# Identity matmuls in TensorE's waits of a two-layer attention and expert kernel

## Chip, cores and metric

The kernel runs on one core of a Trainium2 chip. The metric is the time on the device of one execution, in microseconds (us). Five engines work side by side and meet at semaphores: TensorE (PE, matrix products, with its weight loads as PEld), VectorE (DVE), ScalarE (ACT), GpSimd (POOL) and SyncE (SP), which here issues most transfers.

## What is computed

The input x has 32 sequences of 128 tokens with 128 features. Two layers follow, each with gated cross-attention to a context of the same shape (16 heads of 8 features) and a gated mixture of eight experts:

```python
x = x + tanh(g_xattn[0]) * attention0(layernorm(x), ctx)     # with biases and output weights
x = x + tanh(g_ffn[0])   * experts0(layernorm(x))            # 128 -> 256 -> 128
x = x + tanh(g_xattn[1]) * attention1(layernorm(x), ctx)     # no output weights
x = x + tanh(g_ffn[1])   * experts1(layernorm(x))            # 128 -> 512 -> 128
```

In experts0 each expert takes its T/E = 512 likeliest of the T = 4096 tokens, and a token goes to one expert:

```python
_, top_idx = jax.lax.top_k(pT, cap)
tok2exp = jnp.where(assigned, jnp.argmax(masked, axis=0), jnp.argmax(pT, axis=0))
h = gelu(xt @ W1[e]) @ W2[e];  out = out + gate[:, None] * h
```

In experts1 each token goes to its two likeliest experts, with their weights scaled to the sum one.

## The kernel before

Each engine has one program, written out by hand, and the order in it is the order of execution; `wait_ge` on semaphores is all that ties the engines together.

**Attention** works on 16 pairs of sequences in a software pipeline of slots (`pair_slots`): slot p does the last steps of older pairs and the first ones of younger pairs. p runs from -4 to 18 in layer 0 and from -4 to 20 in layer 1. In slot p, pair p+3 (`f`) is transposed, normalized (L865) and projected to keys and queries (L892, L894), pair p+2 (`r`) to values (L881), pair p+1 (`m`) has its scores for the maxima (L847, eight groups, in the banks `MB`, read by VectorE's L1218), pair p (`a`) and p-1 (`b`) their scores (L835, in the banks `ST`) and the sums of values (L970), pair p-2 (`z`) the output weights (L923, layer 0), pair p-3 (`y`) the transposition of its normalized rows (L908) and the router's logits (L934). Keys and queries go through memory (`spread`) and come back in another layout (SP, L456 and L457), so the scores of pair 0 in slot -1 wait for that. In slots -4 to -1 the pipeline fills and in slots from 16 on it empties; PE then has only a part of a slot's work. In layer 1, GpSimd gathers the results of the first expert layer in the filling slots (L614) and scatters rows to the experts' regions in the others (L627).

**Routing** of layer 0 follows its last slot: VectorE searches a threshold for each expert in 15 rounds, with one small product of PE in each (L993); `rank()` counts positions (L979, L980), VectorE writes the one-hot parts of the token list (L1508, L1513), PE multiplies them in four parts (L1005), VectorE turns the sum into the list (L1517) and then makes the tables of tiles (L1420). GpSimd's gathers wait for the list, PE's first tile for the tables. In layer 1 the routing is done group by group within the slots, and at the end only the order of the tiles is made (transposition at L1012, then L1015), before SP reads the tables and starts the loads of the tiles' rows (L502).

**Expert tiles**: 39 of 128 rows in layer 0 and 39 of 256 rows in layer 1. In one turn of its loop PE transposes tile i+1 (L1027), multiplies tile i by the first weights (L1035, hidden layer) and tile i-1 by the second ones (L1045). As that is the order in PE's program, the first hidden product stands behind the second tile's transposition. ScalarE takes the transposed rows (L790) and applies the gelu (L795, L801), VectorE copies the weights (L1542) and the results.

A helper `transpose` (L819) stands for all transpositions in the profile: L819 with the tile's name tells which.

Of the kernel before, what the change touches and what calls it, by code (L numbers as in the profile page):

```python
# [9 lines left out]
BF16 = mybir.dt.bfloat16  # L10
# [167 lines left out]
def program(nc, at, x_in, ctx_in, gates_in, wsq_in, wg_in, vec_in, w0_in, w1_in, const_in,  # L178
# [9 lines left out]
    with ExitStack() as ctx:  # L188
# [623 lines left out]
        @block.tensor  # L812
        def _(pe):
            pe.wait_ge(loaded, 16 * LOADS)
            nc.tensor.matmul(PO[:, 0:D], VEC[:, D + 2:D + 3].broadcast_to([P, P]), WSQ[:, 3, :], start=True,
                             stop=True).then_inc(bias_done, 1)

            def transpose(to, of, n=P):
                return nc.tensor.transpose(to, of, ident[0:n, 0:n])  # L819

            def attention_slot(layer):
                WQ, WK, WV = (WSQ[:, 4 * layer + k, :] for k in range(3))

                def slot(p, pair):
                    f, r, m, a, b, z, y = pair(3), pair(2), pair(1), pair(0), pair(-1), pair(-2), pair(-3)

                    def scores(x, i):
                        if x:
                            c, g = i // G, i % G
                            if i == 0:  # L830
                                pe.wait_ge(SHF[x.u], 32 * (x.h + 1))
                                if x.g == 0:
# [5 lines left out]
                                             start=True, stop=True).then_inc(s_banks, 1)  # L838

                    def scores_for_maxima(i):  # L840
                        if m:
                            c, g = i // G, i % G
                            if i == 0:
                                pe.wait_ge(SPREAD[m.u], 80 * (m.h + 1))
                            pe.wait_ge(m_read, before(8 * m.g + i - 1))
                            for j in range(J):
                                last = nc.tensor.matmul(MB[i % 2][:, j * P:(j + 1) * P],  # L847
                                                        QS[0:96, m.r, J * g + j, c * P:(c + 1) * P],
                                                        KS[0:96, m.r, g, c * P:(c + 1) * P], start=True, stop=True)
                            last.then_inc(m_banks, 1)  # L850
# [3 lines left out]
                    if a:  # L854
                        pe.wait_ge(m_read, 8 * a.g + 8)
                        pe.wait_ge(hl_done, r.g + 1 if r else PAIRS * (layer + 1))
                        transpose(PG[0:32, 256:256 + P], MX[:, a.u, :]).then_inc(m_t, 1)
                    if f:
                        pe.wait_ge(x_norm, f.g + 1)
                        if m:  # L860
# [40 lines left out]
                    scores_for_maxima(4)  # L901
                    if y:
                        pe.wait_ge(n_copied, y.g + 1)
                        if r:
# [24 lines left out]
                    if y:  # L929
                        if y.g == 0:  # L930
                            pe.wait_ge(rest_loaded, 16 * REST)
                        pe.wait_ge(n_kept, y.g + 1)
                        for c in range(2):
# [5 lines left out]
                    scores(a, 3)  # L939
                    if b:  # L940
                        pe.wait_ge(av_kept, b.g + 1)
                        if layer == 1:
# [40 lines left out]
            def expert_layer(layer):  # L983
                if layer == 0:
# [14 lines left out]
                    pe.wait_ge(mask_ready, ROUNDS + 5)  # L999
                    rank()  # L1000
                    pe.wait_ge(ids, 1)
                    for b in range(B):
                        if b in PARTS:
                            pe.wait_ge(positions, PARTS.index(b) + 1)
                        last = nc.tensor.matmul(PA[:, 0:BLOCKS], POS[:, b, :], IDS[:, b, :], start=(b == 0), stop=(b == B - 1))  # L1005
                    last.then_inc(listed, 1)
                else:
                    pe.wait_ge(g_mask, len(GROUPS) + 1)
                    nc.tensor.matmul(PG[:, 0:NEEDED * E].rearrange("p (k e) -> p k e", e=E), ONES[:, :], MASKG[:, :, 0, :], start=True,
                                     stop=True).then_inc(ranked, 1)  # L1010
                    pe.wait_ge(order_ready, 1)
                    transpose(PF[:, 0:P], ONE[:, 0:1].broadcast_to([P, P])).then_inc(order_t, 1)  # L1012
                    pe.wait_ge(order_ready, 2)
                    for k in range(4):
                        last = nc.tensor.matmul(PA[:, k * NTM:(k + 1) * NTM], VALUES[:, k:k + 1].broadcast_to([P, P]), PLACE[:, 0:NTM],  # L1015
                                                start=True, stop=True)
                    last.then_inc(ordered, 1)
                hid = HID[layer]
                M = hid // P
# [624 lines left out]
```

## Time and profile before

| | |
|---|---|
| Median of 3 runs | 762.02 us (761.8 to 762.91) |
| Profiled execution: its time / its span | 762.38 us / 760.5 us |
| Busy: PE, VectorE, ScalarE, GpSimd | 73%, 66%, 47%, 41% of the span |
| Matmul instructions | 5568 |
| Mean granted clock of TensorE | 0.854 of 2.4 GHz |
| Chain that ended last | PE 63%, VectorE 13%, issue 10%, ScalarE 6% |

The profile shows one execution. Its page cuts the span in 40 slices of 19 us and gives the busy share of each engine in tenths, and under them the clock that TensorE was granted, also in tenths (9 is all of it; 5 is half, 1.2 GHz). A timeline row has start, duration, engine, line, operation, out<-in, shapes and count; in brackets stand the idle time just before it and what ended it. A plain float32 product appears as two instructions each. A chain row has start, duration, engine and line of one piece of the chain of work that ended last.

### The profile page before, as it was taken

To read this page: it belongs to the slowest core of one execution; us is meant where nothing else is said; L and a number is where in the kernel's file an instruction comes from. 1 tells how busy PE (TensorE), PEld (TensorE's weight loads), DVE (VectorE), ACT (ScalarE), POOL (GpSimd) and SP (SyncE) were. 2 spreads that over 40 slices of the span, in tenths; PEclk is the share of its full clock that TensorE was granted. 3 is DMA by queue.
4 is the path that set the end of the run, shared out by engine and by line. 5 is a ranking of instruction groups with operands and counts; after the bars stand their busy time and mean duration, and the time that the engine had idled before them with its cause. 6 is when DMAs were issued, how large, how long until landed. Compare 5 with 4: busy or idle time off the path is not lost.

```text
span 760.5 us, 17337 instructions
## 1 busy us (share of the span) xinstructions
PE 557.0 (73%) x5568; PEld 445.6 (59%) x5568; DVE 503.5 (66%) x1617; ACT 355.2 (47%) x860; POOL 308.9 (41%) x431
## 2 busy tenths in 40 slices
PE   4789999998411178855878988977730699999992
PEld 2567777765300066743556766655420599998992
DVE  5889988875388824325879998976444155566653
ACT  2267777777331033321346765755520355554550
POOL 5413322212100165517642226554557145555553
PEclk9599999999655569985789999999755799999997
DMA  5344444430100023334544555331011122333343
GB/s 174 90 135 129 128 130 138 140 99 17 38 41 0 6 64 84 76 61 115 139 125 143 163 156 168 92 106 45 27 36 61 46 72 72 113 104 122 117 124 119
DMA packets 99863, 72.57 MB, mean 95 GB/s; under 512 B 13272, under 2 KB 93272, under 8 KB 99752
## 3 DMA queue, kind: packets, MB, share of 16 engines
q1 hardware_dynamic: 88496, 53.64, 24.3%
q0 software_dynamic: 6816, 14.10, 6.4%
q10 hardware_dynamic: 4464, 3.73, 1.7%
q8 instruction: 47, 0.77, 0.4%
q14 instruction: 40, 0.33, 0.1%
HBM read 42.14 MB, written 29.85 MB: 95 GB/s over the span
## 4 chain that ended last, share of the span: by engine, by line
PE 63%; DVE 13%; issue 10%; ACT 6%; DMA 3%; SPq 2%; POOL 2%; another core or an unknown queue 1%; POOLq 0%; ACTq 0%; DVEq 0%
PE bank L1045 13%; PE bank L1035 12%; PE bank L819 8%; PE bank L847 7%; PE bank L970 7%; PE bank L835 7%; PE bank L881 2%; ACT OT L759 2%; PE bank L892 2%; DVE PT L1449 2%; PE bank L894 2%; DVE MX L1218 2%; ACT XT_HL_WR L735 1%; PE bank L923 1%; PE bank L934 1%
## 5 line engine op out<-in xcount | busy, mean ns | idle before, releaser
L702 ACT ACTIVATE PT<-bank 128x512 f32<-128x512 f32 x256 | 152.2, 598 | 116.4 <-PE bank L835 103.8
L1218 DVE TENSOR_REDUCE MX<-bank 128x4 f32<-128x512 f32 x256 | 172.8, 682 | 37.4 <-PE bank L847 29.5
L847 PE MATMUL bank<-KS,QS_N 96*128 96x128 f16 x1024 | 107.8, 231 | 14.2 <-DVE MX L1218 7.9
L1045 PE MATMUL bank<-WALL,HT 128*128 x780 | 106.8, 285 | 15.0 <-ACT HT L795 7.7
L1045 PEld LDWEIGHTS bank<-WALL,HT 128*128 128x128 f32 x780 | 99.0, 197 | 24.7 <-issue 22.7
L662 POOL DMA_INDIRECT returned<-PT,META_ROW x78 | 80.4, 1031 | 79.7 <-DVE PT L1570 63.1
L1035 PE MATMUL bank<-XGT,XT_HL_WR 128*128 128x256 f32 (+1 forms) x468 | 103.6, 360 | 0.2
L847 PEld LDWEIGHTS bank<-KS,QS_N 96*128 96x128 f16 x1024 | 79.8, 105 | 40.2 <-issue 14.2
L835 PE MATMUL bank<-QS_N,KS 98*128 98x512 f16 x256 | 101.4, 402 | 1.3 <-DMA QS_N<-MH 0.6
L790 ACT ACTIVATE XGT<-bank 128x128 f32<-128x128 f32 (+1 forms) x78 | 25.9, 331 | 132.8 <-PE bank L819 109.3
L1035 PEld LDWEIGHTS bank<-XGT,XT_HL_WR 128*128 128x128 f32 x468 | 81.8, 204 | 7.5 <-issue 0.6
L627 POOL DMA_INDIRECT dispatched<-N,SLOT x64 | 63.3, 988 | 39.3 <-issue 15.5
L970 PE MATMUL bank<-PT,VA 128*32 128x128 f32 x2048 | 73.7, 286 | 0.5 <-issue 0.4
L801 ACT ACTIVATE HT<-bank,XT_HL_WR 128x256 f32<-128x256 f32 x156 | 63.0, 477 | 19.6 <-PE bank L1035 11.5
L649 POOL DMA_INDIRECT PT<-normed,LIST x39 | 37.3, 957 | 83.6 <-DVE LIST L1517 59.8
L970 PEld LDWEIGHTS bank<-PT,VA 128*32 128x32 f32 x2048 | 55.0, 114 | 20.4 <-issue 13.8
L598 POOL TENSOR_SCALAR MINUS<-MV_N 128x2 f32<-128x2 f32 x32 | 7.6, 238 | 135.0 <-DVE MV_N L1101 135.0
L1542 DVE COPY XT_HL_WR<-WALL 128x256 f32 (+1 forms) x78 | 29.9, 384 | 39.5 <-issue 25.5
L1567 DVE TENSOR_TENSOR PT<-bank,WALL 128x256 f32<-128x256 f32 x39 | 16.6, 425 | 45.4 <-PE bank L1045 43.2
L819 PE MATMUL bank<-CONST,PT 128*128 128x128 f32 x117 | 27.8, 293 | 23.2 <-DMA PT<-dispatched 10.4
L614 POOL DMA_INDIRECT HT<-returned,SLOT x32 | 31.5, 986 | 24.6 <-DMA returned<-PT 15.9
L819 PE MATMUL bank<-CONST,OT 128*128 128x128 f32 x128 | 23.2, 309 | 24.4 <-ACT OT L759 21.3
(234 smaller groups left out, 909.6 us busy)
## 6 DMA issues: line engine op xcount, KB each, us to landing
spread<-XT_HL_WR SPq DMA_DIRECT2D x96, 128.0 KB
QS_N<-spread SPq DMA_DIRECT2D x128, 48.0 KB
KS<-spread SPq DMA_DIRECT2D x32, 192.0 KB
PT<-dispatched SPq DMA_DIRECT2D x39, 132.0 KB
WALL<-in_w SPq DMA_DIRECT2D x8, 578.0 KB
CT<-in_ctx SPq DMA_DIRECT2D x32, 128.0 KB
returned<-PT SPq DMA_DIRECT2D x39, 64.0 KB
WALL<-in_w ACTq DMA_DIRECT2D x8, 256.0 KB, 2.8
```

The costliest lines, as they stand in the source:

```text
L627: pool.indirect_dma_start(xs[:, :], bass.IndirectOffsetOnAxis(ap=SLOT[:, k, b:b + 1], axis=0), N[:, b, :], None).then_inc(SCAT[d.s], 16)
L649: pool.indirect_dma_start(XG6[:, i % 6, 0:D], None, normed[:, :], bass.IndirectOffsetOnAxis(ap=LIST[:, i:i + 1], axis=0)).then_inc(XA[i % ...
L662: pool.indirect_dma_start(ys[1][:, :], bass.IndirectOffsetOnAxis(ap=META_ROW[:, a.f, c:c + 1], axis=0), YS[:, a.f, c, :], None).then_inc(S ...
L702: nc.scalar.activation(PT[:, c, 4 * g:4 * g + 4, :].rearrange("p j q -> p (j q)"), ST[i % 2][:, :], ACT.Exp, scale=SCALE[layer]).then_inc( ...
L801: last = nc.scalar.activation(HT[:, a.u, m, :], bank[2 * a.u + m // 2][:, TILE * (m % 2):TILE * (m % 2) + TILE], ACT.Gelu, bias=WR[:, a.t, ...
L819: return nc.tensor.transpose(to, of, ident[0:n, 0:n])
L835: nc.tensor.matmul(ST[i % 2][:, :].rearrange("p (j q) -> p j q", j=J), KS[0:98, x.r, g, c * P:(c + 1) * P], QS[0:98, x.r, J * g:J * g + J, ...
L847: last = nc.tensor.matmul(MB[i % 2][:, j * P:(j + 1) * P], QS[0:96, m.r, J * g + j, c * P:(c + 1) * P], KS[0:96, m.r, g, c * P:(c + 1) * P ...
L970: last = nc.tensor.matmul(PA[32 * g:32 * g + 32, 256 * c + P * (j // 2):256 * c + P * (j // 2) + P], VA[:, b.r, c, head(g, j), :], PT[:, c ...
L1035: last = nc.tensor.matmul(bank[2 * a.u + m // 2][:, n * (m % 2):n * (m % 2) + n], WR[:, a.t, m * P:(m + 1) * P], XGT[:, a.u, 0:n], start=T ...
L1045: last = nc.tensor.matmul(bank[6 + a.u][:, c * D:(c + 1) * D], HT[:, a.u, m, c * P:(c + 1) * P], WALL[:, bass.ds(r + (W1COLS[layer] + m * ...
L1218: V.tensor_reduce(out=MX[:, m.u, 2 * J * g + c:2 * J * (g + 1):2], in_=MB[i % 2][:, :].rearrange("p (j k) -> p j k", j=J), op=ALU.max, axi ...
```

## The change

PE gets more products, whose results nobody reads. A helper multiplies the identity (float32, 128 by 128) by itself, n times, into a bank that is not in use at that place; six more at the very start multiply parts of a zeroed buffer as bfloat16, 512 columns each, behind a new wait for that buffer's first two memsets. They stand ahead of waits in program order: in the filling slots (`entering`), in the emptying slots (`leaving`), and in the routing ahead of the expert tiles of both layers. No other engine's program changes, and no wait is taken away.

```diff
+            pe.wait_ge(set_dve, 2)
+            idle = VA[:, 0, :, :, :].rearrange("p c h w -> p (c h w)").bitcast(BF16)
+            for k in range(6):
+                nc.tensor.matmul(ST[0][:, :], idle[:, 0:P], idle[:, 512:1024], start=True, stop=True)
             pe.wait_ge(loaded, 16 * LOADS)
...
+            def stay_busy(to, n):
+
+                for k in range(n):
+                    nc.tensor.matmul(to[:, 0:P], ident, ident, start=True, stop=True)
...
+                    entering, leaving = p < 0, p >= PAIRS
+
                     def scores_for_maxima(i):
                         if m:
+                            if entering:
+                                stay_busy(ST[0], 4 if i == 0 else 1 if i < 5 else 2)
...
                     if f:
+                        if entering:
+                            stay_busy(ST[0], (28 * layer, 5, 1)[p + 3])
                         pe.wait_ge(x_norm, f.g + 1)
...
                     if y:
+                        if leaving:
+                            stay_busy(MB[0], 3)
                         pe.wait_ge(n_copied, y.g + 1)
...
+                        if leaving:
+                            stay_busy(MB[0], 1)
                         pe.wait_ge(n_kept, y.g + 1)
...
                     if b:
+                        if leaving:
+                            stay_busy(MB[0], 3)
                         pe.wait_ge(av_kept, b.g + 1)
...
                     rank()
+                    stay_busy(MB[0], 16)
                     pe.wait_ge(ids, 1)
                     for b in range(B):
                         if b in PARTS:
+                            if b:
+                                stay_busy(MB[0], 2)
                             pe.wait_ge(positions, PARTS.index(b) + 1)
...
                     last.then_inc(listed, 1)
+                    stay_busy(MB[0], 10)
...
                     transpose(PF[:, 0:P], ONE[:, 0:1].broadcast_to([P, P])).then_inc(order_t, 1)
+                    stay_busy(MB[0], 7)
                     pe.wait_ge(order_ready, 2)
...
                     last.then_inc(ordered, 1)
+                    stay_busy(MB[0], 14)
```

## Rows read from the trace of the kernel before

**Rows 1.** Page: granted clock in 40 slices; shares of the chain by engine.
```profile
PEclk9599999999655569985789999999755799999997
PE 63%; DVE 13%; issue 10%; ACT 6%; DMA 3%; SPq 2%; POOL 2%; another core or an unknown queue 1%; POOLq 0%; ACTq 0%; DVEq 0%
```

**Rows 2.** Chain: products back to back, at the low clock twice, then the high.
```profile
31.93 0.96 PE bank L881 x4
...
35.56 0.44 PE bank L835
...
606.65 1.78 PE bank L1045 x16
```

**Rows 3.** Timeline, 0 to 41 us: start and filling of layer 0.
```profile
2.03 0.09 DVE L1069 MEMSET VA<- 128x32 f32 x1
...
5.05 0.79 PE L815 MATMUL bank<-WSQ,VEC 128*128 128x128 f32 x2 [5.05 <-DMA GATES<-in_gates]
...
8.23 1.06 PE L894 MATMUL bank<-XT_HL_WR,WSQ 128*128 128x256 f32 x2
...
12.25 0.69 PE L819 MATMUL bank<-CONST,XN 128*128 128x128 f32 x2 [2.96 <-DVE XN L1261]
...
17.77 0.40 PE L847 MATMUL bank<-KS,QS_N 96*128 96x128 f16 x4 [1.42 <-DMA KS<-spread]
...
23.05 3.51 POOL L557 MEMSET KS<- 2x4096 f16 x1
...
34.07 1.06 PE L894 MATMUL bank<-XT_HL_WR,WSQ 128*128 128x256 f32 x2
```

**Rows 4.** Timeline, emptying of layer 0: transposition of OT in slot 16.
```profile
194.96 0.63 PE L819 MATMUL bank<-CONST,OT 128*128 128x128 f32 x4 [0.32 <-DVE X L1282]
```

**Rows 5.** Timeline, 258 to 276 us: token list and first tiles of layer 0.
```profile
258.36 0.56 PE L1005 MATMUL bank<-PT,HT 128*128 128x39 f16 x12 [10.12 <-DVE HT L1513]
...
260.55 0.45 PE L1005 MATMUL bank<-PT,HT 128*128 128x39 f16 x8 [0.69 <-DVE HT L1513]
261.15 0.31 PE L1005 MATMUL bank<-PT,HT 128*128 128x39 f16 x4 [0.15 <-DVE HT L1513]
266.07 0.47 PE L819 MATMUL bank<-CONST,PT 128*128 128x128 f32 x1 [4.61 <-DVE TBL L1420]
...
271.40 1.22 PE L1045 MATMUL bank<-WALL,HT 128*128 x4 [1.68 <-issue]
...
274.55 1.06 PE L1035 MATMUL bank<-XGT,XT_HL_WR 128*128 128x128 f32 x4
```

**Rows 6.** Windows of 1.5 us; behind the busy times: mean clock, DMA share, GB/s.
```profile
276.00:277.50 1.50, 0.00 (x0) 0.00 (x0) 0.29 (x1) 0.64 (x3) 0.02 (x1) 0.97 0.37 44
...
340.50:342.00 1.50, 0.00 (x0) 0.00 (x0) 0.00 (x0) 0.00 (x0) 1.14 (x2) 0.64 0.17 44
```

**Rows 7.** Timeline, 344 to 372 us: filling of layer 1.
```profile
346.75 0.69 PE L819 MATMUL bank<-CONST,XN 128*128 128x128 f32 x2 [9.70 <-DVE XN L1261]
...
361.36 0.72 POOL L574 TENSOR_TENSOR RSTD<-VE,EXPO 128x2 f32<-128x2 f32 x1
...
362.44 0.59 DVE L1261 TENSOR_SCALAR XN<-X,MV,RSTD 128x128 f32<-128x128 f32 x2
```

**Rows 8.** Chain: the last product of layer 0's tiles.
```profile
336.34 0.72 PE bank L1045 x4
```

**Rows 9.** Timeline, 539 to 568 us: emptying of layer 1, slot 16.
```profile
548.60 0.69 PE L819 MATMUL bank<-CONST,N 128*128 128x128 f32 x2 [1.03 <-ACT N L716]
...
551.08 1.02 PE L934 MATMUL bank<-WG,NT 128*128 128x8 f32 x4
```

**Rows 10.** Timeline, 566 to 606 us: tables and first tiles of layer 1.
```profile
577.33 0.31 PE L1015 MATMUL bank<-PLACE,VALUES 128*128 128x39 bf16 x4 [2.19 <-DVE PLACE L1386]
...
596.50 0.69 PE L819 MATMUL bank<-CONST,PT 128*128 128x128 f32 x2 [10.40 <-DMA PT<-dispatched]
...
596.98 3.56 PE L1035 MATMUL bank<-XGT,XT_HL_WR 128*128 128x256 f32 x8
```

## The prediction

> **What bounds the kernel now.** I read the page first: the chain that ended last is 63% TensorE (PE), but the clock row (40 slices of 19 us) shows four troughs: 19 to 38 us, 190 to 285, 342 to 399 and 532 to 608, with digits down to 5, the low level of 1.2 GHz [rows 1]. They are the filling and emptying of the two attention layers and the routing behind them; elsewhere the digit is 9, 2.4 GHz. In them PE waits for others, and what it does between the waits is slow. The change can pay only in and right behind the troughs, and the question of each is whether PE or something else ends last there. So I read next, trough by trough, the chain, the timeline, and the windows for the moment at which the clock moves.
>
> **Prices.** One added matmul is float32, 128 columns, and runs as two instructions, as all plain float32 matmuls here do. Sixteen such instructions back to back took 1.78 us at the high clock, so 0.22 us for one added matmul; at the low clock four took 0.96 us, 0.48 for one, of which some is the start, so I take 0.45 in a row of them [rows 2]. The six bfloat16 ones at the start have 512 columns; the float16 row of 512 columns took 0.44 us at the low clock [rows 2], so six take 2.6 us. By count the diff adds 151 float32 matmuls (20 and 48 in the two fillings, 15 in each emptying, 32 and 21 ahead of the expert tiles), so 302 instructions and six more, to 5568. Nothing is added on another engine, and no DMA.
>
> **Start and filling of layer 0.** The new wait, for the first two memsets, is over at 2.1 us; PE's next real wait ends at 5.05 [rows 3]. Six take until 4.8: no cost. What follows ran at half rate although the page's clock row starts high: two instructions of 256 columns took 1.06 us at 8.23 us, as long as the same pair at 34.07 in the trough [rows 3]. With the clock up by 7 us, L892 and L894 would save 0.43 each (two instructions of 0.43 at half rate, the rest of 1.06 being the end of the pipeline), 0.85 in all, on the way to the first transfer of keys. But the six and L815 come only just ahead, so I take half: -0.4. The five ahead of the next x_norm wait (2.96 us long [rows 3]) take 2.2 us: no cost. They can make L881, L892 and L894 behind them fast, 3 times 0.43, -1.3; but the rest of that wait and a transpose lie between, so I take a quarter, -0.3. The four ahead of the keys take 1.8 us at the low clock against a wait of 1.42 [rows 3] (+0.4), 0.9 at the high one (0). The single ones behind them stand between a matmul of values and scores that VectorE waits for, up to +0.45, but what comes next is a memset of GpSimd of 3.51 us [rows 3], behind which VectorE's normalization stands; PE has leisure there at either clock, and the same pause may let the clock fall. So slot 0, a PE chain at the low clock up to L894 at 34.07, gains at most 1.2, where VectorE's eight maxima and the rest of its slot become late next; I take -0.3. Sum -1.0, bounds +0.8 and -3.4.
>
> **Emptying of layer 0.** Three matmuls stand ahead of each transposition of normed rows, one ahead of the router's matmul, three ahead of the transposition of OT. The last has a wait of only 0.32 us [rows 4], so it comes 0.35 later at the high clock and 1.0 at the low; VectorE and ScalarE are in another pair's normalization then, so I count nothing. The three in slot 18 stand in the longest wait of this stretch, for the last normalized rows, and cost nothing. What can be gained is L923 and the transposes at the high clock, two times 0.43. I take -0.3; bounds -0.9 and +0.7.
>
> **Ahead of layer 0's tiles.** Sixteen take 3.5 to 7.2 us in a wait of 10.12 [rows 5]: no cost. The pairs between the parts of the token list do cost: the third part starts at 260.55 and the last, of four matmuls, at 261.15 after a wait of 0.15 [rows 5]. Two at the low clock take 0.9; with the third part pushed by 0.3 itself, the last part starts near 262.0, 0.8 late; at the high clock 0.05. The list stands behind it, and behind that VectorE's tables and GpSimd's first gathers, so this is on the path. PE's wait of 10.12 before is longer than the sixteen last, so the low clock is likelier: +0.6. The ten take at most 4.5 us and the wait for the tables, 4.61 us [rows 5], moves with the list: no cost.
> The tiles then start at the low clock, which rose only about 276.1 (mean 0.97 in the window from 276.0 [rows 6]). Up to there the path has the first hidden matmuls, y0 at 271.40 (four instructions, 1.22 us, after a wait of 1.68 [rows 5]) and four more groups of that kind up to the one at 274.55; five groups at 0.43 (half of two instructions' 0.86) and small change give -2.4. But transposes, ScalarE's table and that wait of 1.68 lie between, and the clock can fall in them, so I take half, -1.2; bounds 0 and -3.0, the latter if the next dip goes too.
>
> **Filling of layer 1.** Twenty-eight take 6.2 us at the high clock, which they inherit from the tiles, in a wait of 9.70 [rows 7]: no cost. At the low clock they would take 12.6, +2.9; but the clock fell only 3.9 us after the last tile in the old trace (340.9, from the mean of 0.64 in its window, against an end at 337.06 [rows 6, 8]), and they close that gap. The first transposes and L892, L894 then save about 1.2, but VectorE's next normalizations wait for GpSimd, whose gathers and RSTD run back to back: the RSTD at 361.36 ends at 362.08, and the normalization started 0.36 behind it [rows 7]. So only 0.4 comes through there. Slot 0 behind it ran partly at the low clock again (digit 7 in the slice up to 380 us [rows 1]); with 14 matmuls in slot -1 it may stay high, worth 0.8 until VectorE is late next. I take -1.2; bounds +2.9 and -2.0.
>
> **Emptying of layer 1 and its tables.** This stretch is at the low clock [rows 1]. Three take 1.35 us in a wait of 1.03 (+0.3), and one stands ahead of L934, which is on the chain (+0.45), and three ahead of OT's transposition [rows 9]; against that L934 and L970 may become fast. I take +0.3; bounds -0.5 and +2.1. Seven take 3.15 us at the low clock, and the wait that they stand in is 2.19 [rows 10]: +1.0 at the low clock, 0 at the high. PE has been idle nearly all the time before, so it is low; but the stretch behind (SyncE's issue of the tiles' rows) may absorb some. +0.6. The fourteen end by 585 at the latest; then PE waits 10.40 us for tile 1's rows, and only at 596.98 comes the first hidden matmul, 3.56 us where the high clock makes it 1.8 [rows 10]. After such a pause the clock was low in every case here: 0, bound -1.7. The Trainium skill (TensorE: Matmul & The Clock Gate, Part 1, "What's actually happening") says that half rate is the default state and activity only releases it; the trace agrees, by the fall at 340.9. By that rule the fourteen are too early, and so is most of the sixteen.
>
> **Sum.** -1.0 - 0.3 + 0.6 - 1.2 - 1.2 + 0.3 + 0.6 = -2.2 us. The profiled execution took 762.38 us (span 760.5), 0.36 above the median of the three runs, 762.02. So 760.2 for it, and 759.8 for the median.
>
> **The rivals.**
> (1) *The clock holds in both fillings*: -3.4 and -2.0 in place of -1.0 and -1.2, so 756.6. For it: the 20 and 48 matmuls stand where PE was idle. Against: GpSimd's memset and gathers pace those slots. The same skill page, in the same part, puts the whole ramp penalty of a typical kernel below 1% of its span; here that would be an estimate of 7.6 us, a ceiling that this case also keeps.
> (2) *Each burst is over before the work it should speed up*: the clock falls in the pauses that remain, as at 340.9; gains only in the first pair (-0.4), two groups of the tiles' start (-0.6) and GpSimd's 0.4, costs 0.6, 0.3 and 0.6: 762.1.
> (3) *The added matmuls outlast their waits at the low clock*, in layer 1's emptying and tables and in the token list: +2.1, +1.0 and +0.8, less 1.2 kept of the gains: +2.7, so 764.7. It decides if the clock is low when slot 16 of layer 1 begins (it is now) and nothing behind L934 and OT has slack.
> (4) *The matmuls of the identity don't raise the clock at all*: the costs of (3) without the gains, 765.9. Against: float32 matmuls of just this shape ran from 271.40 to 275.6, and the clock rose at 276.1 [rows 5, 6]. The skill page's Part 4 says that transposes, which also multiply by the identity, don't engage the high clock; the added ones are plain matmuls, and no row here has transposes alone for long.
>
> **How the numbers follow.** Forecast 0.46, (1) 0.16, (2) 0.22, (3) 0.12, (4) 0.04. About 0.2%, 1.5 us, is what a measurement of this kernel can tell from no change. Three quarters of the forecast's weight lies under 760.5, with all of (1) and a little of (2): faster 0.52. The rest of the forecast and most of (2) are the same: 0.31. (3), (4) and an edge of (2): slower 0.17. The range reaches to (1) below and past (2) into (3) above: 756.0 to 763.8; the forecast's own is 758.3 to 761.3.
>
> **What would show it.** Right: L892 and L894 of the first pair near 0.6 us instead of 1.06; the last part of the list 0.3 to 0.8 us later; y0 earlier against the list; layer 1's first scores about 0.4 us ahead of GpSimd's pace; tile 0 of layer 1 still slow, near 3.5 us; the clock row higher at 0 to 40 and 337 to 380 us. Wrong: a clock that stays at 0.50 through a burst (4); a first hidden matmul of layer 1 near 1.8 us (the pause doesn't cool); the pauses of several engines at once, as ahead of 277 us, coming elsewhere or in another number, which moves 2 to 3 us each.

## The result, and the profile after

The changed kernel is slower: median 770.31 us against 762.22 of the kernel before on the same chip, ratio 1.0101 (95% interval 1.0072 to 1.0131). The forecast was 759.8 with a range up to 763.8; the sign was wrong, and the time lies outside. Ratios here compare fast executions alone, and the profile of `e1_filling` below (764.27 us) is of a slow one. The profiled execution took 766.97 us (span 764.3), so its trace shows about half of the loss; a second profile of the same kernel, from the experiments (`e8_all`, span 767.8), is read beside it. In the changed kernel L819 has become L823 (L815 is L819), L894 is L909, L1005 L1029, L1015 L1041, L1035 L1062, and the added products are L828.

The page's clock row, its chain by engine, and the group of the added products:

```profile
PEclk8899999999855669998699999998856699999997
PE 60%; DVE 11%; SPq 9%; issue 8%; ACT 5%; DMA 4%; POOL 1%; another core or an unknown queue 1%; POOLq 0%; ACTq 0%; DVEq 0%
L828 PE MATMUL bank<-CONST 128*128 128x128 f32 x302 | 53.6, 330 | 1.0 <-issue 1.0
```

Against [rows 1], 9 slices of the clock row stand below 8 where 13 did, and the mean granted clock rose from 0.854 to 0.880. So the products do raise the clock, and the kernel is slower all the same. 302 float32 instructions were added, as counted, and with the six at the start the program has 5876; the prediction's 5568 is the count of the kernel before.

To find the time I cut each trace at the same instructions. "Without" are the profiles of experiments below that lack the part in question (11 to 16 of them); their spread is what one profile can be off by. All in us:

```
stage, by lines of the kernel before           before   after   e8_all   without (mean)
start to layer 0's last sums of values L970    193.65  194.89  193.00   192.4-194.3 (193.1)
to the first round of the routing L993          18.10   17.03   17.53    17.5-18.1  (18.0)
token list, first L1005 to end of last           3.10    4.32    4.33     3.1-3.1   (3.1)
layer 0's first L1035 to its last L1045         69.59   66.60   70.18    65.1-68.6  (67.0)
to layer 1's fifth pair's sums of values        87.73   87.02   87.39    85.6-88.2  (86.8)
to its last pair's                             119.89  122.51  122.54   119.8-122.0 (120.9)
to the transposition of the order L1012         30.00   31.58   31.52    26.0-30.1  (28.9)
to layer 1's first hidden product L1035         22.31   24.10   25.34    22.0-22.9  (22.4)
to the end                                     163.57  163.63  163.30   161.8-165.1 (163.2)
```

Three stages stand clear of the spread as a loss: the token list (+1.2), the end of layer 1's slots (+1.4 to +5.5) and the tables (+1.2 at least, +2.3 between the means). The emptying of layer 0 is the one gain (-0.7 between the means; `e8_all` lies at the edge of the spread). The steady slots of layer 1 come out 0.5 above the spread, 1.6 above the mean. By the means these five places add up to 1.2 + 2.7 + 2.3 - 0.7 + 1.6 = 7.1 us. Against the kernel before's own profile the end of layer 1's slots lost 1.5, not 2.7: its 30.00 lies at the upper edge of that spread.

**The token list.** Timeline of the changed kernel (rows as in [rows 5]):

```profile
258.54 0.56 PE L1029 MATMUL bank<-PT,HT 128*128 128x39 f16 x12 [4.05 <-DVE HT L1540]
258.93 1.20 PE L828 MATMUL bank<-CONST 128*128 128x128 f32 x4
259.93 0.47 PE L1029 MATMUL bank<-PT,HT 128*128 128x39 f16 x8
260.23 1.20 PE L828 MATMUL bank<-CONST 128*128 128x128 f32 x4
261.23 0.47 PE L1029 MATMUL bank<-PT,HT 128*128 128x39 f16 x8
261.53 1.20 PE L828 MATMUL bank<-CONST 128*128 128x128 f32 x4
262.53 0.34 PE L1029 MATMUL bank<-PT,HT 128*128 128x39 f16 x4
```

None of the parts behind the first waits any more (no brackets): the three pairs are TensorE's own chain at the low clock.

**End of layer 1's slots, and tables.** Timeline of the changed kernel: the last transposition of OT with VectorE's reciprocal, which waits for it; then the rows that answer to [rows 10], with VectorE's first step on the tables between them:

```profile
553.55 0.81 PE L823 MATMUL bank<-CONST,OT 128*128 128x128 f32 x4 [1.65 <-issue]
...
554.15 1.49 PE L828 MATMUL bank<-CONST 128*128 128x128 f32 x6
...
555.43 0.63 PE L823 MATMUL bank<-CONST,N 128*128 128x128 f32 x2
...
558.03 0.36 DVE L1275 RECIPROCAL RC<-bank 128x32 f32<-128x32 f32 x1 [3.42 <-remote]
...
576.58 0.47 PE L823 MATMUL bank<-CONST,ONE 128*128 128x128 f32 x1 [5.41 <-DVE ONE L1400]
...
576.85 3.19 PE L828 MATMUL bank<-CONST 128*128 128x128 f32 x14
...
579.91 0.32 PE L1041 MATMUL bank<-PLACE,VALUES 128*128 128x39 bf16 x4
580.06 3.81 PE L828 MATMUL bank<-CONST 128*128 128x128 f32 x27
...
591.22 0.20 DVE L1416 COPY FILLED<-bank 128x39 f32<-128x39 f32 x1 [11.80 <-remote]
...
600.20 0.69 PE L823 MATMUL bank<-CONST,PT 128*128 128x128 f32 x2 [1.19 <-DMA PT<-dispatched]
...
600.68 3.62 PE L1062 MATMUL bank<-XGT,XT_HL_WR 128*128 128x256 f32 x8
```

VectorE starts on the tables 11.3 us after TensorE began their product ("remote": the semaphore's update came when nothing shown was ending). In the old trace:

```profile
577.68 0.20 DVE L1389 COPY FILLED<-bank 128x39 f32<-128x39 f32 x1 [0.84 <-PE bank L1015]
```

that is 0.35 us after the start at 577.33 [rows 10]. The Trainium skill (Perfetto Trace Analysis, "Tensor Engine Instruction (MATMUL, LD_WEIGHTS)") says that the end of a matmul in a profile is worked out, and that its semaphore update is sent and spreads after that. This trace agrees in the order; the delay, 11.3 us, is far larger than the product, 0.32. TensorE had gone on with the fourteen by then, from 580.06, so it is the signal that was late, rather than the product. The reciprocal, too, starts 4.48 us behind OT's transposition; in the kernel before it was 2.96, without any product there. The experiments went for these two delays first.

### The profile page after: what moved, and what is told of

It reads as the page before. It is cut to its first block, busy times and chain, and to the rows that moved or that the text cites. A ratio compares the mean times of both kernels' runs of the same rounds, so it can differ in the third digit from the quotient of the medians.

```text
span 764.3 us, 17953 instructions
## 1 busy us (share of the span) xinstructions
PE 595.0 (78%) x5876; PEld 485.7 (64%) x5876; DVE 505.1 (66%) x1617; ACT 355.1 (46%) x860; POOL 309.1 (40%) x431
## 4 chain that ended last, share of the span: by engine, by line
PE 60%; DVE 11%; SPq 9%; issue 8%; ACT 5%; DMA 4%; POOL 1%; another core or an unknown queue 1%; POOLq 0%; ACTq 0%; DVEq 0%
PE bank L1072 13%; PE bank L1062 11%; PE bank L823 8%; SPq L498 7%; PE bank L860 7%; PE bank L844 6%; PE bank L991 6%; DVE PT L1476 2%; ACT OT L759 2%; PE bank L907 2%; PE bank L909 2%; PE bank L896 2%; DVE MX L1245 2%; ACT XT_HL_WR L735 1%; PE bank L940 1%
## 5 line engine op out<-in xcount | busy, mean ns | idle before, releaser
L1062 PE MATMUL bank<-XGT,XT_HL_WR 128*128 128x256 f32 (+1 forms) x468 | 102.1, 356 | 0.2
L1062 PEld LDWEIGHTS bank<-XGT,XT_HL_WR 128*128 128x128 f32 x468 | 80.0, 199 | 7.8 <-ACT XGT L790 0.7
L828 PE MATMUL bank<-CONST 128*128 128x128 f32 x302 | 53.6, 330 | 1.0 <-issue 1.0
L828 PEld LDWEIGHTS bank<-CONST 128*128 128x128 f32 x302 | 49.0, 241 | 2.3 <-issue 1.5
L823 PE MATMUL bank<-CONST,OT 128*128 128x128 f32 x128 | 21.5, 292 | 24.7 <-ACT OT L759 21.3
```

The costliest lines, as they stand in the source:

```text
L828: nc.tensor.matmul(to[:, 0:P], ident, ident, start=True, stop=True)
L1062: last = nc.tensor.matmul(bank[2 * a.u + m // 2][:, n * (m % 2):n * (m % 2) + n], WR[:, a.t, m * P:(m + 1) * P], XGT[:, a.u, 0:n], start=T ...
```

## The experiments

Each kernel is the one before with the part named, unless a diff is said to be against the changed kernel. Ratios are to the kernel before on the same chip, with 95% intervals.

**The four places, one at a time.**

```diff
+            for k in range(6):
+                nc.tensor.matmul(ST[0][:, :], idle[:, 0:P], idle[:, 512:1024], start=True, stop=True)
...
+                                stay_busy(ST[0], 4 if i == 0 else 1 if i < 5 else 2)
...
+                            stay_busy(ST[0], (28 * layer, 5, 1)[p + 3])
```

> Only the products of the start and of the filling slots of both layers are added, none behind them. Three theories for the 8 us that the whole change cost. LENGTH (added products that outlast their waits in the emptying of layer 1, in the token list and in the tables delay the path; the fillings are harmless): -2 us here, 760. CLOCK (the work added in the fillings makes the clock fall again a little later, as it fell from 38.5 to 41.9 us in the changed kernel and not in the one before; that costs more than the faster filling gives): +3 to +5 us, 765 to 767, with a fall behind the filling of layer 0 in the profile. STREAM (it matters only that TensorE's program is longer, so that code of several engines arrives later): about +2.5 us for a third to half of the added instructions (142 of 308 here), wherever they stand.

```diff
+                        if leaving:
+                            stay_busy(MB[0], 3)
...
+                        if leaving:
+                            stay_busy(MB[0], 1)
...
+                        if leaving:
+                            stay_busy(MB[0], 3)
```

> Only the products of the emptying slots are added (15 in each layer). LENGTH: +2 us, 764; of it -1 in layer 0 and +2 to +3 in layer 1, where the transposition of the last normalized rows behind three added products came 1.1 us later and the scatter's last group 1.85 later. CLOCK: 0, 762, within 1 us, as nothing is added in the fillings. STREAM: +1.5 us for 60 of the 308 instructions.

```diff
+                    stay_busy(MB[0], 16)
...
+                                stay_busy(MB[0], 2)
...
+                    stay_busy(MB[0], 10)
```

> Only the products around layer 0's token list are added (sixteen ahead, three pairs between the parts, ten behind). LENGTH: +1.2 us at the list (1.03 us for each pair at the low clock showed on the chain), less 1 to 2 where the first tiles run at the high clock: 0, 762 within 1. CLOCK: -1, 761. STREAM: +1.7 us for 64 of the 308 instructions.

```diff
+                    stay_busy(MB[0], 7)
...
+                    stay_busy(MB[0], 14)
```

> Only the seven and the fourteen products of layer 1's tables are added. LENGTH: +1 to +2 us, 763 to 764: the seven delay VectorE's tables by 0.7, and with them SyncE's loads of the rows. CLOCK: 0, 762, or less where the first hidden product is fast. STREAM: +1.1 us for 42 of the 308 instructions, or +4 if the stall of 11.8 us of VectorE behind the table's product (it started 0.35 us behind that product before) comes from them.

Measured: filling 0.9999 (0.9971 to 1.0028), emptying 1.0005 (0.9973 to 1.0037), list 1.0017 (0.9987 to 1.0047), tables 1.0043 (1.0015 to 1.0070). Only the tables are clear of no change. By stages the list took 4.03 in place of 3.10, the emptying of layer 0 17.52 in place of 18.0, and the tables 24.06 with VectorE idle again (11.71) before its step. The end of layer 1's slots took 29.89 with its products alone, no more than before. So LENGTH holds for the list by its stage (its time is not clear of no change) and isn't shown for layer 1's emptying; CLOCK falls, as the filling costs nothing that shows: the fall from 39 to 42 us came there too, but also in three later kernels with nothing in the filling (`e6_fourteen`, `e7_behind`, `e11_earlier`). STREAM falls, as 142 instructions cost nothing that shows and 42 the most.

**The seven and the fourteen apart, and the fourteen moved.** The first two runs keep one of the two lines of the tables' diff each; the third has

```diff
                 pe.wait_ge(tables_ready, layer + 1)
+                if layer == 1:
+                    stay_busy(MB[0], 14)
```

and the last is the whole change again.

> Only the seven products ahead of the tables' product of layer 1. In the two profiles with seven and fourteen, VectorE's first step on the tables began 11.7 and 11.8 us behind the tables' product, where it had begun 0.35 to 0.41 behind it in four profiles without them, and layer 1's first hidden product stood 24.1 us behind the transposition of the order, against 22.3 to 22.7. SIGNAL (the signal of a product reaches VectorE late when TensorE goes on with added products right behind it, while GpSimd's scatters run): the seven stand behind the transposition whose signal VectorE waits for (order of the tiles), so that step may come 0.3 to 1 us later, but the tables' step follows its product in 0.4; 22.3 to 23 us to the first hidden product, time +0.5. DELAY (the seven outlast VectorE's work, and the rest follows): 23 us and +0.7. CODE (VectorE's code arrives late because TensorE's is longer): 11 us again in one of the two kernels at least, by chance of where the code blocks end.

> Only the fourteen products behind the tables' product of layer 1. SIGNAL: VectorE's first step on the tables again 11 us behind the product, 24 us from the order's transposition to the first hidden product, time +1.5 to +2. DELAY: nothing of this, 22.5 us and time the same, since TensorE waits 10 us for rows behind them. CODE: as for the seven.

> The same fourteen products, put behind TensorE's wait for the tables, so that they start only when VectorE has finished the tables and no signal of TensorE is awaited. SIGNAL: VectorE's first step 0.4 us behind the product, 22.5 us to the first hidden product, time the same as before, or 1 less where the first hidden product runs at the high clock (1.8 in place of 3.4 us). CODE: the stall of 11 us stays or moves, since TensorE's program has the same length. DELAY: the same time.

> The whole change once more, on the chip on which the parts run. SIGNAL and the sum of the parts by the stages of the profiles (first filling +2.2, first emptying -0.8, list +1.0, second emptying +2.3, tables +1.7, second filling 0 to 2): +6 to +8 us. If only the parts' times counted that were measured alone (-0.1, +0.4, +1.3, +3.2): +5 us.

Timeline with the seven alone (product L1023):

```profile
571.65 0.34 PE L1023 MATMUL bank<-PLACE,VALUES 128*128 128x39 bf16 x4
...
582.41 0.20 DVE L1397 COPY FILLED<-bank 128x39 f32<-128x39 f32 x1 [11.10 <-remote]
```

and with the fourteen alone (product L1022):

```profile
575.32 0.32 PE L1022 MATMUL bank<-PLACE,VALUES 128*128 128x39 bf16 x4 [1.64 <-DVE PLACE L1394]
...
575.68 0.20 DVE L1397 COPY FILLED<-bank 128x39 f32<-128x39 f32 x1 [0.41 <-issue]
```

SIGNAL had it the wrong way round: what runs behind a product does not delay its signal, what ran ahead of it does. DELAY foresaw no stall at all. CODE allows this pair of results. Against it stands that the wait ends with TensorE's update ("remote"), so VectorE was ready for it, and that below the stall goes by the number of instructions ahead and is gone when the same seven meet no scatters. From the order's transposition to the first hidden product it took 23.89 with the seven, 22.31 with the fourteen, 22.52 with them moved. Times: 1.0019 (0.9991 to 1.0048), 0.9989 (0.9960 to 1.0018) and 0.9985 (0.9959 to 1.0011), none clear. The whole change: 1.0079 (1.0049 to 1.0109), so its loss stands on another chip.

**What of the seven delays the signal: their time, their number, their place?** In place of `stay_busy(MB[0], 7)`:

```diff
+                    for k in range(14):
+                        nc.tensor.matmul(MB[0][:, 0:P], BEFORE[:, :], BEFORE[:, :], start=True, stop=True)
```

> In place of the seven float32 products ahead of layer 1's tables' product (fourteen instructions in the profile, 3.2 us at the low clock) stand fourteen bfloat16 products of the same shape: as many instructions in half the time or less. The seven alone held VectorE's first step on the tables 11.1 us behind its product; the fourteen behind that product did not (0.41). So it is what TensorE ran ahead of the product. COUNT (the signal of the product comes behind something that each earlier instruction leaves, some 0.75 us for each of the fourteen): again 9 to 12 us. TIME (it matters that TensorE is still busy when VectorE's part for the product is ready): they end before it is ready, so 0.4 us.

The next has `stay_busy(MB[0], 3)` there, and the one after it the seven one wait earlier:

```diff
+                    stay_busy(MB[0], 7)
                     pe.wait_ge(order_ready, 1)
```

> Three of the seven products remain (six instructions, 1.4 us at the low clock). COUNT: the signal is late by about 0.75 us for each of six instructions less the time until the product, 2 to 5 us. TIME: they end before VectorE's part is ready, so 0.4 us.

> The same seven products, but ahead of TensorE's wait for the order of the tiles, which lasts 5.4 us: they are over before the order's transposition. COUNT: the signal of that transposition, which VectorE waits for, comes 4 to 7 us late (in kernels without the seven VectorE's next step on it began 1.3 to 3 us behind), and the one of the tables' product little or not. TIME: no stall at either place, 22.5 us from the transposition to the first hidden product.

The rows, first fourteen short ones, then three, then the seven earlier, one profile of each:

```profile
573.45 1.70 PE L1021 MATMUL bank<-BEFORE 128*128 128x128 bf16 x14
...
576.17 0.31 PE L1024 MATMUL bank<-PLACE,VALUES 128*128 128x39 bf16 x4 [1.02 <-DVE PLACE L1395]
...
585.71 0.20 DVE L1398 COPY FILLED<-bank 128x39 f32<-128x39 f32 x1 [9.60 <-issue]
```

```profile
574.92 0.32 PE L1023 MATMUL bank<-PLACE,VALUES 128*128 128x39 bf16 x4 [1.22 <-DVE PLACE L1394]
...
575.27 0.20 DVE L1397 COPY FILLED<-bank 128x39 f32<-128x39 f32 x1 [0.41 <-PE bank L1023]
```

```profile
567.43 3.33 PE L824 MATMUL bank<-CONST 128*128 128x128 f32 x14
...
572.99 0.32 PE L819 MATMUL bank<-CONST,ONE 128*128 128x128 f32 x1 [2.22 <-DVE ONE L1381]
...
580.01 0.35 DVE L1392 TENSOR_SCALAR_CACHE_REDUCE PLACE<-bank,ONE 128x128 bf16<-128x128 f32 x1 [2.06 <-remote]
...
582.75 0.31 PE L1023 MATMUL bank<-PLACE,VALUES 128*128 128x39 bf16 x4 [9.45 <-remote]
589.79 0.20 DVE L1397 COPY FILLED<-bank 128x39 f32<-128x39 f32 x1 [8.91 <-remote]
```

Number, not time: fourteen instructions of half the time, over before VectorE's part was ready, put the step 9.5 us behind the product's start, as COUNT said. But three products (six instructions) delay it by nothing, where COUNT said 2 to 5, so it isn't a fixed delay for each instruction. Moved ahead of the transposition, the seven delay VectorE's next step to 7.0 us behind it (before: 576.08 against 574.67), as COUNT said, and the product's signal by another 7.0, which it did not.

**The change without four items, and these alone.** The first diff is against the changed kernel.

```diff
-                    entering, leaving = p < 0, p >= PAIRS
+                    entering, leaving = p < 0, p >= PAIRS and layer == 0
...
-                            if entering:
+                            if entering and layer == 0:
                                 stay_busy(ST[0], 4 if i == 0 else 1 if i < 5 else 2)
...
-                            if b:
-                                stay_busy(MB[0], 2)
...
-                    stay_busy(MB[0], 7)
```

> The whole change without four items that the profiles hold for its cost: the pairs between the parts of the token list (+1.1), layer 1's emptying (+2.1), the seven (+1.9), and the products between the first scores of layer 1's filling (the first sums of values came 2.4 us later with them). If these are the cost: 761 to 763 where before is 762.4, that is -1.5 to +0.5, with -0.7 in layer 0's emptying as the only gain that shows. If instead the length of TensorE's program or the fillings of layer 0 cost: +3 us and more, since 236 of the 302 added instructions are still there.

The profile counts 218 of the 302 instructions in it, not 236, and its ratio is 0.9997 (0.9965 to 1.0030). So those cost nothing that shows, and gain nothing either. Its complement has the other 84 (not 66 and 28):

> The complement of the run without four items: only the pairs of the token list, the emptying of layer 1, the seven, and the products between the first scores of layer 1's filling, 66 of the 302 added float32 instructions plus 28. If the cost lies in them: all of it, +6 to +8 us. If it needs the other products (a longer program, the clock in the first filling, heat of all together): +3 or less.

1.0046 (1.0021 to 1.0070), about 3.5 us: these four items cost, but less than the whole. The two kernels together lost 0.0043 of the time, the whole change 0.0079 and 0.0101; that leaves 2.7 to 4.4 us, known to about 4 us either way (an estimate from the intervals). So it isn't shown that a part of the loss needs the whole change; the four places one at a time add up to 0.0064. One thing does need all of the filling: the way from layer 0's last product to layer 1's first sums of values is 42.8 to 43.2 us in the three profiles that have it, 40.4 in the change without the four items and 39.7 in the four alone. The next kernel has one half of layer 1's filling:

```diff
+                    entering, leaving = p < 0 and layer == 1, p >= PAIRS
...
+                            if entering:
+                                stay_busy(ST[0], 4 if i == 0 else 1 if i < 5 else 2)
```

> Only the products between the first scores for the maxima in layer 1 (four, four single ones, three pairs, in the slot before the first). From the end of layer 0's tiles to layer 1's first sums of values it took 39.8 to 41.2 us in kernels without any product there and 42.8 to 43.2 in the three profiles with all of the filling's. If these cost it: 42.5 to 43. If the twenty-eight and the five ahead of the normalized rows cost it (or the clock that they move): 40 to 41.

It took 40.1 here. So neither half of layer 1's filling costs it alone. In the two profiles of the whole change it is back by the fifth pair (table), so this is not the missing loss. The single time was 751.7, so the kernel ran again:

> The products between layer 1's first scores alone, once more and with times, since the one look at them took 751.7 us where the kernel before took 756.7 to 763.9. CHANCE (that look had the short stretch of 26.1 us at the end of layer 1 and a quick first run of pairs, by the phase of the clock's falls): the same time as before. GAIN (the products hold the clock up in layer 1's first slots): 3 us or more faster, and the profile again with 45 us from the first pair's sums of values to the fifth's, against 47.

0.9971 (0.9949 to 0.9993), with 48.3 us to the fifth pair and 28.7 in the last slots: the two short stages of the first profile did not come again. As the best of thirteen ratios just clear of 1, I take it for chance rather than a version that wins.

**Do the late signals need the scatters?** The seven alone, and GpSimd's last 21 scatters held back by a wait:

```diff
+                        if layer == 1 and p == 18:
+                            pool.wait_ge(tables_ready, 2)
                         for k, b in todo:
                             dispatch(k, b)
```

> The seven products alone, as in the run that had VectorE's first step on the tables 11.1 us behind its product, and GpSimd's last 21 scatters held back until the tables are made (so that the whole takes some 15 to 25 us longer, which is not the question). SCATTERS (a signal of TensorE is late behind fourteen instructions only while GpSimd's scatters run): 0.4 us. ALONE (fourteen instructions ahead of a product in a waiting TensorE make its signal late by themselves): 9 to 12 us again.

```profile
571.97 3.19 PE L826 MATMUL bank<-CONST 128*128 128x128 f32 x14
...
574.96 0.34 PE L1025 MATMUL bank<-PLACE,VALUES 128*128 128x39 bf16 x4
575.34 0.20 DVE L1399 COPY FILLED<-bank 128x39 f32<-128x39 f32 x1 [1.86 <-PE bank L1025]
```

In this one profile they do: 0.38 us after the product's start, with the same seven ahead of it and the next scatter only at 577.25. (It took 764.51 us, one time.) It fits that the token list, where no scatter runs, has a fixed 6.0 us from its end to the first hidden product in every profile, the sixteen and the pairs or not.

**The emptying of layer 1.** With `BEFORE` in place of `ident` in the helper, in that layer alone; then with float32 in layer 0 as well.

> The fifteen products of layer 1's emptying alone, as bfloat16: half the instructions, a quarter of the time. VectorE's reciprocal behind the last OT transposition began 1.84 us behind its end without added products, 3.04 with the emptying's alone and 3.67 in the whole change. COUNT (late signals by number of instructions): between 2.2 and 2.8 us. TIME (products on the path): 1.8 to 1.9, and from the last sums of values to the transposition of the order 23.0 us, as without, against 24.7 to 26.2 with the float32 ones.

> The products of the emptying slots alone, float32 in layer 0 (where they gained 0.65 us and no scatters run) and bfloat16 in layer 1 (fifteen instructions in place of thirty). LATE SIGNALS (layer 1's emptying lost 1.9 us by the late signals behind thirty instructions, and gains from a clock that stays high where the signals are in time, as in the one look at the bfloat16 ones: 26.1 us from the last pair's sums of values to the order's transposition, against 30): 2 to 4 us faster than before. CHANCE (that stretch is 26 or 30 us by the phase of the clock's falls, which other kernels also showed without any product there): within 1 us of before, and about half of such profiles at 30.

Last transposition of OT and reciprocal: first the float32 emptying alone (`e2_emptying`), then the short one:

```profile
545.22 0.66 PE L819 MATMUL bank<-CONST,OT 128*128 128x128 f32 x4 [1.00 <-ACT OT L759]
...
548.92 0.36 DVE L1261 RECIPROCAL RC<-bank 128x32 f32<-128x32 f32 x1 [2.70 <-remote]
```

```profile
546.00 0.66 PE L819 MATMUL bank<-CONST,OT 128*128 128x128 f32 x4
...
546.70 0.35 DVE L1261 RECIPROCAL RC<-bank 128x32 f32<-128x32 f32 x1
```

At this clock (0.66 for the transposition) the reciprocal starts 0.7 to 0.8 us behind the transposition's start in four profiles with no or short products, and 3.7 behind it with the float32 ones (fourteen of the thirty instructions stand ahead of it), here and in `e14_four`. At the low clock (1.12) it is 1.5 to 3.0 without products; in the two profiles of the whole change, where the clock fell within the transposition (0.81 and 0.76), it is 4.5. So the float32 products delay this signal by some 3 us and undo what the clock gained. The short ones (seven ahead) did not in this profile; in the next they did in part (2.3 us), and the time was 0.9994 (0.9966 to 1.0023).

The stage's length goes with this delay, products or not: 26.0 to 26.1 us from the last pair's sums of values to the order's transposition where it is 0.7, 28.4 to 29.3 where it is 1.5 to 2.3, 30.0 to 30.1 where it is 3.0, 29.9 and 30.5 where it is 3.7 to 3.8, 31.5 to 31.6 where it is 4.5 (`e1_filling`, 28.3 at 0.8, falls out of line). That fits a signal on the path, on which the kernel before already loses some 4 us; but the short delays stand at the high clock and the long ones without products at the low, and no run sets the two apart. The 26.1 us of the first profile came without any product, too (`e3_list`, `e16_scores1`): CHANCE holds there, and no version is shown to beat the kernel before.

## Why the prediction was wrong

- **Which step failed.** The two terms of layer 1's emptying and tables, +0.3 and +0.6, price added products by their length ("Seven take 3.15 us at the low clock, and the wait that they stand in is 2.19 [rows 10]: +1.0 at the low clock, 0 at the high"). Measured: +2.3 (22.4 to 24.7) for the tables, and +2.7 (28.9 to 31.6) for the last slots, or +1.5 against the kernel before's own 30.00; against the means some 4 us above the terms. In the tables the length was nearly right (the product came 3.33 us behind the transposition's start in the profile, 2.66 before); what was missing is that the signal behind it arrived 11 us late. That the seven alone do this is shown; for the last slots, the products alone delayed the reciprocal, but the stage took no longer (29.89).
- **Why only 2 of the 11 us count.** In the kernel before, SyncE issues tile 0's load 6.8 us after it began to read the tables (579.02), and the first hidden product stands 11.2 us behind that. In the changed kernel it reads them at 592.42, when the scatters are nearly over, and takes 3.8 and 4.5. So the first hidden product follows the last scatter's end by 5.6 to 6.8 us where the signal is in time and by 7.5 to 9.4 where it is late, apart from the kernel with the scatters held back. It does not wait for that scatter itself: there the first hidden product came at 582.91 and the scatters ended at 603.74. Load and last scatter, before and after (x6 takes in the next five loads):

```profile
585.79 19.58 SPq L502 DMA_DIRECT2D PT<-dispatched  x6
...
590.17 0.96 POOL L627 DMA_INDIRECT dispatched<-N,SLOT  x1 [0.30 <-issue]
```

```profile
591.82 0.96 POOL L627 DMA_INDIRECT dispatched<-N,SLOT  x1 [0.30 <-issue]
...
596.20 12.86 SPq L502 DMA_DIRECT2D PT<-dispatched  x6
```

- **The token list** was mis-sized: +1.2 where I took +0.6 with 0.8 as the bound. I let the first two pairs hide in waits of the parts; in the trace all three stand in TensorE's own chain. +1.1 is the mean of four profiles.
- **The filling of layer 0** (-1.0) brought nothing: 193.95 as the mean of two, 193.1 without. The rows said why: L894 takes 0.99 us at 7.01 in the changed kernel, not 0.6; the clock fell again at 11.2 and 28.3 us, in the pauses that the products leave. *The tiles' start* (-1.2): from the list's end to the first second product (L1045) 9.43 us against 9.94, so -0.5, and over the whole stage nothing shows. *The filling of layer 1* (-1.2): nothing at the fifth pair. These three terms make 3.4 us of the 10 by which the forecast missed; the stages show 0.5 of them at most.
- **Right:** layer 0's emptying (-0.3 forecast, -0.7 measured, within its bounds), for the reason given: the clock stays at 1.00 from 198 to 205.5 us, where it was 0.50 (0.74 in `e8_all`). Layer 1's first hidden product stayed cold (3.62). The products raise the clock, so rival (4) is out. The windows of both kernels, before first:

```profile
198.00:205.50 7.50, 3.36 (x15) 2.87 (x15) 1.68 (x9) 2.31 (x7) 1.45 (x4) 0.50 0.11 35
```

```profile
198.00:205.50 7.50, 4.14 (x31) 3.51 (x31) 1.85 (x10) 2.98 (x8) 1.91 (x6) 1.00 0.07 21
```

- **The rivals.** Rival (2), bursts over before their work, describes the fillings and the tiles. Rival (3) named the places of the loss, layer 1's emptying, tables and token list, but with the wrong mechanism in the first two, and so 764.7 was too little. Together they would have given the sign; I gave them 0.22 and 0.12, and discounted the tables' +1.0 because SyncE's issue might absorb some of it.
- **Open.** Of 8 us (6 by the second chip), about 3.5 are shown in the four items alone; the rest is not tied to a part. A place for some of it may be the steady slots of layer 1: 122.5 us in both profiles of the whole change against 120.9, at a mean clock of 0.90 against 0.92 in the kernel before from 493 to 543 us; whether the moved falls of the clock are its cause wasn't tried. What holds the signals back, and at which number between six and fourteen instructions, is open too; the cases with short products, three products, the seven earlier and the scatters held back rest on one profile each.

## What to carry to other kernels

An added instruction whose result nobody reads still has a price: it stands ahead of a signal. Before filling an engine's waits, look which signals leave it just after, and whether GpSimd's indirect transfers run meanwhile; put the filling behind the last signal that somebody waits for, as the fourteen were. And price a higher clock by the stage that it is in: where the stage waits for another engine or for transfers, as in both fillings here, 2.4 GHz saved nothing that showed.

## What the runs showed that I had not expected

- While GpSimd's scatters run, a signal of TensorE reached VectorE 9.5 to 13.8 us after the product's start with fourteen instructions run shortly ahead of it, 7.0 us with them one wait earlier, and in time (0.35 to 0.4 us) with six, with the fourteen behind it, or with the scatters held back.
- It is not TensorE's alone. With the seven ahead of the transposition, VectorE's signal to TensorE took 1.86 us (580.89 to 582.75), where it was 0.05 to 1.05 in the others in which TensorE was idle. And in the kernel before, SyncE's two short steps ahead of a tile's load (L502) took 0.72 and 0.69 us for tile 0, while the scatters ran; their medians over all tiles are 0.04 and 0.03.
- Without products in that stretch, too, the reciprocal stood 3.0 us behind its transposition in six profiles, 1.5 to 2.3 in five, all at the low clock, and 0.7 to 0.8 in three, all at the high one: 2 us are lost there, or not, from one profile to the next.
